# Cross-attention of a Perceiver block: TensorE takes scores and maxima of two groups of keys in one block, then two mixes

## What was changed

TensorE's loop over a head takes two groups in one step: four scores with four maxima between them, and then the mixes of the group before and of this one (`mix(g - 1)`, `mix(g)`). `AHEAD` goes from 10 to 12. `shift` follows the mixes of the step g = 2, `total` of the head before those of g = 4 (with waits for the two copies of the shift ahead of it). On VectorE `invert_sums` and `normalise` move to behind the maxima 8 and 9; on ScalarE the copy of the shift moves from behind the exponential 11 to behind 9. The wait for `head_done` moves to the first mix of a head.

```diff
--- before.py
+++ after.py
@@ -44,7 +44,7 @@
 NBUF = 4
 MAXW = BANK
 NMAX = TT * (S // MAXW)
-AHEAD = 10
+AHEAD = 12
 RING = 3
 QUAD = 32
 EPS = 1e-5
@@ -656,7 +656,7 @@
                                          ACT.Exp, scale=SCALE).then_inc(probs, 1)
                     if n == 4 and not first:
                         finish(g0 - 1)
-                    if n == 11 and not (isinstance(it, int) and NBUF * it + u == H - 1):
+                    if n == 9 and not (isinstance(it, int) and NBUF * it + u == H - 1):
                         stack_shift(g0 + 1, 4 * it + u + 1)
 
             def stack_shift(g0, head):
@@ -999,26 +999,28 @@
                     for k in range(AHEAD, NMAX):
                         head_max(g0 + 1, u + 1, k)
                     row_max(g0 + 1, u + 1)
-                    if not first:
-                        invert_sums(g0 - 1, u + 1)
                 if left >= 2:
                     head_max(g0 + 2, u, 0)
                 if left >= 1:
                     max_first_part(g0 + 1, u + 1)
-                    if not first:
-                        normalise(g0 - 1, u + 1, head - 1)
                     max_second_part(g0 + 1, u + 1)
                 if left >= 2:
-                    for k in (1, 2):
+                    for k in (1, 2, 3):
                         head_max(g0 + 2, u, k)
                 if left >= 1:
                     stack_shift(g0 + 1, head + 1)
                 if left >= 2:
-                    for k in range(3, AHEAD):
+                    for k in range(4, 9):
                         head_max(g0 + 2, u, k)
-                if left == 0:
+                if not first:
                     invert_sums(g0 - 1, u + 1)
+                if left >= 2:
+                    head_max(g0 + 2, u, 9)
+                if not first:
                     normalise(g0 - 1, u + 1, head - 1)
+                if left >= 2:
+                    for k in range(10, AHEAD):
+                        head_max(g0 + 2, u, k)
 
             def add_bias(b):
 
@@ -1371,7 +1373,10 @@
                 pe.wait_ge(max_split, g0 + 1)
                 if g0 >= 2:
 
-                    pe.wait_ge(head_done, g0 - 1)
+                    pe.wait_ge(o_sb, g0 - 1)
+                if g0 >= 4:
+
+                    pe.wait_ge(head_done, g0 - 3)
                 for side in range(2):
                     r = SIDE * side + SHIFT
                     for t in range(TT):
@@ -1404,6 +1409,9 @@
                 pe.wait_ge(probs, SCORES * g0 + 2 * (g + 1))
                 if g == 0:
                     pe.wait_ge(v_staged, g0 + 1)
+                    if g0 >= 2:
+
+                        pe.wait_ge(head_done, g0 - 1)
                 for j in range(GK):
                     k = TILES * (j // SK) + SK * g + j % SK
                     last = mm(psum[QUAD * j:QUAD * j + VW, head_bank(g0), 0:T], vst[:, head % 2, k, :],
@@ -1420,21 +1428,25 @@
             def attend(layer, head):
 
                 left = H - 1 - head
-                for g in range(GROUPS):
-
-                    for i in range(2):
+                for g in range(0, GROUPS, 2):
+
+                    for i in range(4):
                         d, k = divmod(AHEAD + 2 * g + i, NMAX)
                         d += 1
                         e, n = divmod(RING + 2 * g + i, SCORES)
                         if left >= e:
                             score(layer, head + e, n, (head + d, k) if left >= d else None)
-                    if g >= 1:
+                    if g >= 2:
                         mix(layer, head, g - 1)
                     elif head >= 1:
                         mix(layer, head - 1, GROUPS - 1)
-                    if g == 4 and left >= 1:
+                    mix(layer, head, g)
+                    if g == 2 and left >= 1:
                         shift(layer, head + 1)
-                    if g == 2 and head >= 1:
+                    if g == 4 and head >= 1:
+                        if left >= 1:
+                            for side in range(2):
+                                pe.wait_ge(shift_sb[side], H * layer + head + 2)
                         total(H * layer + head - 1)
 
             def stack_queries(layer, p):
```

## What the kernel has to compute

```python
def _L0_xattn_ref(query, key, value, Wq, Wk, Wv, Wo, bo):
    ...
    q = (query @ Wq).reshape(b, nq, H, HD).transpose(0, 2, 1, 3)
    k = (key @ Wk).reshape(b, nk, H, HD).transpose(0, 2, 1, 3)
    v = (value @ Wv).reshape(b, nk, H, HD).transpose(0, 2, 1, 3)
    attn = jnp.einsum('bhqd,bhkd->bhqk', q, k) * SCALE
    attn = jax.nn.softmax(attn, axis=-1)
    x = jnp.einsum('bhqk,bhkd->bhqd', attn, v)
    x = x.transpose(0, 2, 1, 3).reshape(b, nq, H * HD)
    return x @ Wo + bo
...
x = x + _L0_xattn_ref(_layernorm(x, axis=-1), ctx_1024, ctx_1024, ...)
x = x + _L0_attn_ref(...)
x = x + _L0_ffn_ref(...)
x = x + _L1_xattn_ref(_layernorm(x, axis=-1), ctx_1024, ctx_1024, ...)
x = x + _L1_attn_ref(...)
x = x + _L1_ffn_ref(...)
```

## Baseline

| what | value |
|---|---|
| three runs | 717.41, 717.44, 715.03 us (median 717.41) |
| profiled execution | 714.1 us, span 712.3 us |
| TensorE matmul busy | 653.7 us, 92% of the span |
| VectorE busy | 529.1 us, 74% |
| ScalarE busy | 414.0 us, 58% |
| 512 maxima of VectorE (line 948) | 315.6 us |
| 512 exponentials of ScalarE (line 655) | 274.7 us |
| 175 to 285 us of the span, in each 10 us | TensorE 10.00, VectorE 9.70 to 9.94, ScalarE 8.12 to 8.70 us busy, granted clock 1.00 |

### Its profile

One profiled execution on the slowest core, in us unless ns is written; L12 is line 12 of the kernel. 1 busy time (PEld: TensorE's weight loads), 2 busy tenths in 40 slices (PEclk: granted clock), 3 DMA queues, 4 the chain that ended last, 5 costly groups with the idle time before them and its releaser, 6 DMA issues.

```text
span 712.3 us, 14994 instructions
## 1 busy us (share of the span) xinstructions
PE 653.7 (92%) x5873; PEld 452.5 (64%) x5873; DVE 529.1 (74%) x1068; ACT 414.0 (58%) x784; POOL 43.9 (6%) x67
## 2 busy tenths in 40 slices
PE   4999998999999999977878999999999858599997
PEld 4888886655555655545656555555555434499997
DVE  4656564889999999723558899999999065568784
ACT  4323234278888888851322688888888623346663
POOL 3000000000000000000000000000000330300000
PEclk9999998589999999997995799999999989599999
DMA  6567678223234237490000232322420100204430
GB/s 214 203 212 255 207 253 221 54 45 90 73 64 89 54 82 174 128 230 12 0 1 0 47 85 51 91 61 76 90 46 2 58 32 1 89 0 163 158 122 17
DMA packets 40025, 68.56 MB, mean 96 GB/s; under 512 B 12177, under 2 KB 23065, under 8 KB 36889
## 3 DMA queue, kind: packets, MB, share of 16 engines
q1 hardware_dynamic: 39960, 67.68, 34.4%
HBM read 50.50 MB, written 17.04 MB: 95 GB/s over the span
## 4 chain that ended last, share of the span: by engine, by line
PE 85%; DVE 8%; DMA 3%; ACT 2%; issue 1%; SPq 1%; DVEq 0%; ACTq 0%
PE psum L1245 83%; DVE mx L948 2%; DMA k_parts<-arena 1%; PE psum L1264 1%; DVE pbuf L1076 1%; DMA pbuf<-in_ctx 1%; PE psum L1296 1%; DMA kst<-k_parts 1%; DVE x L1033 0%; DVE stats L837 0%; DVE rs L855 0%; DVE rs L846 0%; ACT pbuf L655 0%; DVE rs L1131 0%; DVE w_rows L1186 0%
## 5 line engine op out<-in xcount | busy, mean ns | idle before, releaser
L948 DVE TENSOR_REDUCE mx<-psum 128x1 f32<-128x512 f32 x512 | 315.6, 681 | 18.7 <-PE psum L1245 17.8
L655 ACT ACTIVATE pbuf<-psum 128x512 f32<-128x512 f32 x512 | 274.7, 603 | 61.9 <-PE psum L1245 50.3
L1245 PE MATMUL psum<-kst,qst 50*128 50x256 f32 x1024 | 209.2, 328 | 3.0 <-DVE mx L948 1.9
L1245 PE MATMUL psum<-qst,kst 50*128 50x256 f32 x1024 | 202.7, 320 | 0.9 <-ACT pbuf L655 0.5
L1245 PEld LDWEIGHTS psum<-qst,kst 50*128 50x128 f32 x1024 | 143.6, 192 | 90.0 <-ACT pbuf L655 80.4
L1245 PE MATMUL psum<-pbuf,vst 128*17 128x256 f32 x2048 | 163.2, 393 | 0.0
L1245 PEld LDWEIGHTS psum<-kst,qst 50*128 50x128 f32 x1024 | 149.5, 200 | 11.7 <-DVE mx L948 3.1
L1245 PEld LDWEIGHTS psum<-pbuf,vst 128*17 128x17 f32 x2048 | 34.5, 96 | 35.7 <-issue 1.8
L557 POOL COPY vst<-values 128x512 f32<-128x512 f32 (+1 forms) x32 | 19.7, 618 | 522.1 <-PE psum L1245 420.0
L634 ACT ACTIVATE arena<-psum,zero_col 128x512 fp32r<-128x512 f32 x16 | 11.0, 690 | 44.0 <-PE psum L1245 44.0
L1245 PE MATMUL psum<-x_hi,expert_hi 128*128 128x256 f32 x144 | 30.9, 297 | 0.1
(11 more groups left out here) (193 smaller groups left out, 879.1 us busy)
## 6 DMA issues: line engine op xcount, KB each, us to landing
k_parts<-arena SPq DMA_DIRECT2D x16, 1024.0 KB, 4.7
kst<-k_parts SPq DMA_DIRECT2D x64, 256.0 KB, 4.5
kst<-k_parts SPq DMA_DIRECT2D x64, 128.0 KB, 4.6
pbuf<-in_ctx SPq DMA_DIRECT2D x8, 512.0 KB, 4.4
expert_raw<-in_L_ffn_gate_w SPq DMA_DIRECT2D x4, 512.0 KB, 3.9
expert_raw<-in_L_ffn_up_w SPq DMA_DIRECT2D x4, 512.0 KB, 4.8
expert_raw<-in_L_ffn_down_w SPq DMA_DIRECT2D x4, 512.0 KB, 5.7
pbuf<-in_L_ffn_gate_w SPq DMA_DIRECT2D x4, 512.0 KB, 4.0
```

The lines of the kernel that those rows point to most:

```text
L655: nc.scalar.activation(pbuf[:, g % NBUF, n % 2 * BANK:(n % 2 + 1) * BANK], score_bank(g0, n), ACT.Exp, scale=SCALE).then_inc(probs, 1)
L948: nc.vector.tensor_reduce(mx[:, u % 2, k:k + 1], max_bank(g0, k), AX.X, ALU.max).then_inc(max_part, 1)
L1245: return nc.tensor.matmul(o, lhsT, rhs, start=start, stop=stop, **k)
```

## Expected

VectorE and TensorE were taken as nearly balanced, with paired steps waiting on three-bank rings. Four 2.6 us steps plus total, shift and small operations made about 11.35 us a head, some 11 us more over 32 heads: 727 us, between 711 and 737.

## On the chip

New time over old: 1.0676, so slower.

The changed kernel takes 768.59 us (median of 4 runs, 760.58 to 773.06), the kernel before 716.92 us (median of 4). The ratio, taken without the longest run, is 1.0676, with a 95% interval of 1.0608 to 1.0745: about 50 us slower, where 727 us had been forecast.

What follows compares the result with a forecast made beforehand.

Steps and rivals of the forecast that it cites:

- the sum: Cross-attention head: four steps of 2.6 us, total, shift and small VectorE operations, about 11.35 us, 0.36 us more than before.
- the rings make the fourth piece wait: TensorE's paired step: with three banks, fourth score and maximum wait for the step's first exponential and reduction; step 2.6 us.
- the total and the shift: TensorE, each head: the total adds 0.55 us and the shift, 0.29 us long, some 0.2 us to four steps.
- small VectorE operations: VectorE, each head: small operations that no longer fit into a gap add 0.1 to 0.3 us.
- a head's excess, times 32: Both cross-attentions: 0.36 us more a head over 32 heads gives some 11 us of loss.
- The way to the other side: Rival: fourth piece hardly waits, VectorE runs without gaps, time near 711 us; faster by over 0.5% had chance 0.22.
- saved switches: TensorE: half of the switches between score blocks and mixes go, worth about 1 us a head in the rival.

## Review

### Why the prediction went the right way and fell far short

The forecast was 727 us between 711 and 737, slower with a chance of 0.65; 768.59 us were measured, against 716.92 before. The direction was right, and so was the wait that gave it. The size was not: 11 us forecast (which on the 717.41 us before make 728, put down as 727), about 50 measured. One term of the sum was too small, the waits of ScalarE's two copies were left out, and the last two heads of each attention, where TensorE's clock fell, were priced like all others.

**The main cause** is the pairing of two groups in one step. TensorE takes four scores and four maxima in a row, but both have rings of three PSUM banks, and the two mixes then follow without a break. The fourth score waits for ScalarE's first exponential of the same step, the fourth maximum for VectorE's first reduction, and copies that depend on the mixes or on the shift hold ScalarE's queue meanwhile. A head went from 10.99 to 12.23 us. With pairing alone undone and all else of the change kept, a head took 11.24 us and the kernel 723.22 us. Of the 59.0 us between the profiled executions (the longest one after the change), 32.1 lie in the heads up to the last row maximum and 22.3 in the last two heads of each attention.

**That the rings make the fourth piece wait**, at 2.6 us for a step of four scores, four maxima and two mixes, was right in its mechanism and too small. A step with nothing else in it measured 2.74 us: the first reduction was done 1.26 us after the start of the step (forecast 1.25) and the fourth maximum started 0.06 us later, from there to the mixes it took 0.43 us (forecast 0.33), the mixes 0.99 (forecast 1.0). That is 0.14 us a step, 0.56 a head. With the fourth score and maximum moved behind the first mix the clean step fell to 2.45 us and a head to 11.59. A ring of four banks, which would test the ring itself, was not tried.

**That beside the total and the shift only small VectorE operations add to the four steps, 0.1 to 0.3 us a head**, was too little. The sum left out ScalarE's two copies: in its queue they waited 0.81 us for the last mix of the head before and 0.71 us for the shift, where before the change they waited 0 and 0.31 us, and with pairing alone undone 0 and 0.42: the second mix that now stands in front delays them. The Trainium skill (TensorE: Matmul & The Clock Gate, section "Architectural detail: the array is 16× 32×32, not 1× 128×128") states that ScalarE and VectorE take their queues strictly in order; the trace agrees, as the exponentials started only behind the waiting copies. The two steps that the copies touch held 0.50 us a head that nothing else in the sum explains (3.14 less 2.74 and the shift's 0.22; 3.61 less 2.74 and the total's 0.55). With the copies behind later exponentials, a head took 11.99 us, so 0.24 of it is shown to be theirs. The rest did not come back, since VectorE's own copy of the shift, a small operation as the forecast meant them, then set the fourth maximum. With copies and fourth piece both moved a head took 11.36 us and the kernel 730.22 us. So of the 1.24 us that a head lost, 0.64 are the fourth piece's wait, 0.23 more come back with the copies, 0.12 of pairing are not resolved, and 0.25 belong to the other parts of the change, where a wait of 0.37 us behind the total is seen; which of those parts it is was not tried.

**That a head's excess, times 32, is the whole loss** was wrong too. Only 13 heads of each layer had the steady length, and 26 times 1.24 us come to 32.2 us, where 32.1 were lost up to the last row maxima. The last two heads of each attention were no such heads, and their loss was missing from the sum altogether: from the last row maximum to the end 16.3 us became 28.1 and 26.8, since the granted clock was at its lower level (0.50, 1.2 GHz) for most of that stretch. With single groups in the last two heads alone the clock stayed at 1.00 there, the two stretches took 17.4 us each, and the kernel 751.93 us, 16.7 less. Not every paired run of the last heads lost the clock: with the copies moved, layer 0 kept it and took 19.9 us, layer 1 lost it and took 27.7. So some 3.6 us of a layer's loss are the waits and the rest, 7 to 8, the clock.

What makes the clock fall there is not shown. Before it fell in layer 0, TensorE had waited 0.64 us for ScalarE in a paired step without maxima:

```profile
320.65 0.99 PE L1247 MATMUL psum<-qst,kst 50*128 50x256 f32 x4 [0.64 <-ACT pbuf L655]
```

But with the fourth score and maximum moved behind the first mix a wait of 0.64 us stood in the same place, and the clock stayed at 1.00 in both layers. The Trainium skill (the same page, section "A second HAM failure mode: psum-queue depth-cycling") describes, of another kernel, a clock gate that swings between its two levels when TensorE stands idle briefly and often between groups of matmuls as it cycles through PSUM banks; the last heads agree in part, as they have such waits, but the clock fell once and stayed down for some 20 us, and the steady heads, with waits of 0.2 and 0.4 us, kept the upper level.

**The way to the other side**, in which the fourth piece hardly waits and saved switches are worth 1 us a head, did not come about. ScalarE was not behind: it idled 0.73 us before the first exponential of the step behind the total, and 0.17 us before that of the next. Two mixes in a row took 0.99 us instead of twice 0.56, so a pair saves about 0.13 us, 0.5 a head. The Trainium skill (TensorEngine Tiling (Array Packing), section "Key Properties") states that a change of tiling mode drains TensorE; the rows agree that there is something to save, without showing that a drain is its cause. VectorE, with 10.8 us of work in a head of 10.99 before the change, could have turned at most 0.2 us of it into time.

### What to carry to other kernels

Before work is put together into longer runs on one engine, count the buffers: with a ring of three, a fourth piece in a row turns two engines that overlapped into a chain of both, and what follows it (here two mixes) is added to that chain. Then look at every instruction in the other engines' queues that waits for something the longer run delays, as each holds all behind it. Price the first and last rounds of a loop on their own, since they lack part of the work that kept TensorE busy.

### What the hardware showed beyond the expected

- The granted clock in the last heads can go either way in the same execution (layer 0 at 1.00, layer 1 at 0.50 with the copies moved), and costs about 8 us a layer when it falls (27.7 us against 19.9). The four runs of the changed kernel are the longer the lower their mean granted clock: 760.58, 767.54, 769.63 and 773.06 us at 0.933, 0.926, 0.916 and 0.904.
- At the start of an attention the clock is at 0.50 in every kernel, but not for the same time: in layer 1 for 24 us before the change and some 40 us with copies and fourth piece both moved, where the part up to the last row maximum took 192.8 us, against 182.0 in layer 0. What sets this length was not tried.
- TensorE restarted about 0.05 us after the reader of a bank had ended (in the changed kernel an exponential of 0.60 us starts at 213.59, the score that waits for it at 214.24), so of the 1.32 us from the start of a step to its fourth maximum this hand-over is a small part.
